# Table entries read four steps at a time, and a group's marks shared between two engines, in a graph kernel

**Profiler page.** The page is one execution under the profiler, slowest core; times in us unless marked ns, Lnnn a source line. Parts: engine busy times, 40 slices in busy tenths (PEclk is TensorE's granted clock), DMA queues, the critical chain, the costliest instruction groups (busy, mean ns, idle before and its releaser), DMA issues.

```text
span 2875.2 us, 60106 instructions
## 1 busy us (share of the span) xinstructions
PE 1737.3 (60%) x13156; PEld 1445.8 (50%) x13157; DVE 1600.4 (56%) x6216; ACT 909.1 (32%) x2495; POOL 1953.8 (68%) x2209
## 2 busy tenths in 40 slices
PE   2764533444468787776888839555565555555554
PEld 1542433333356666665666624355455555555554
DVE  6755211111167677676666677565656665656564
ACT  1621322222256666666777757200000000000000
POOL 0676777777777666665888830377777777777774
PEclk8866655665589999999999979777777777777786
DMA  3022222222244434342333325422222222222225
GB/s 82 24 51 62 50 54 53 53 53 52 52 129 116 109 100 112 99 115 75 91 91 96 97 58 231 158 54 55 54 55 55 54 55 54 55 54 55 54 54 79
DMA packets 388249, 219.26 MB, mean 76 GB/s; under 512 B 275426, under 2 KB 354182, under 8 KB 388006
## 3 DMA queue, kind: packets, MB, share of 16 engines
q1 hardware_dynamic: 335650, 112.14, 17.0%
q0 software_dynamic: 52480, 105.88, 13.2%
HBM read 133.75 MB, written 87.42 MB: 77 GB/s over the span
## 4 chain that ended last, share of the span: by engine, by line
PE 29%; issue 24%; DVE 21%; POOL 15%; DVEq 5%; SPq 2%; DMA 1%; ACT 0%; POOLq 0%; ACTq 0%
PE bank L1431 28%; POOL rows_d L721 14%; DVE onehots L1094 6%; DVE xs L1215 4%; DVEq L411 3%; DVE area L1117 3%; DVE onehots L1207 2%; DVE sc_b L1098 1%; DVE work L991 1%; DVEq L1117 1%; PE bank L1585 1%; SPq L503 1%; DVE cap_b L1107 1%; DVE work L1035 1%; DVEq L1215 0%
## 5 line engine op out<-in xcount | busy, mean ns | idle before, releaser
L721 POOL DMA_INDIRECT rows_d<-area,idx_a x832 | 861.8, 1036 | 338.6 <-issue 309.6
L764 POOL DMA_INDIRECT area<-msg_d,rec_c x808 | 765.0, 947 | 378.4 <-issue 242.8
L1431 PE MATMUL bank<-area,onehots 128*128 128x128 f32 x3232 | 577.6, 356 | 457.0 <-DVE onehots L1207 226.3
L1431 PEld LDWEIGHTS bank<-area,onehots 128*128 128x128 f32 x3232 | 547.5, 266 | 487.8 <-issue 482.9
L1431 PE MATMUL bank<-table,work 128*128 x5430 | 543.3, 235 | 109.9 <-DVE lr_b L1100 59.8
L1431 PEld LDWEIGHTS bank<-table,work 128*128 128x128 bf16 x5430 | 421.0, 100 | 237.4 <-issue 150.8
L1215 DVE TENSOR_TENSOR xs<-xs,bank 128x256 f32 x808 | 338.3, 419 | 230.6 <-PE bank L1431 115.7
L1351 ACT ACTIVATE onehots<-work,cap_b 128x128 f32<-128x128 bf16 x978 | 303.4, 390 | 163.9 <-DVE cap_b L1107 161.9
L1207 DVE TENSOR_SCALAR onehots<-table,rel_c 128x256 f32<-128x256 f32 x808 | 250.4, 371 | 143.5 <-PE bank L1431 126.0
L1431 PE MATMUL bank<-xs,onehots 128*128 128x130 f32 x1956 | 278.9, 296 | 73.7 <-DVE area L1117 71.3
L734 POOL TENSOR_SCALAR work<-iota_cb,rel_b 128x128 bf16<-128x128 bf16 x450 | 262.6, 605 | 76.6 <-issue 38.0
(11 more groups left out here) (214 smaller groups left out, 1412.2 us busy)
## 6 DMA issues: line engine op xcount, KB each, us to landing
xs<-rows_d SPq DMA_DIRECT2D x489, 132.0 KB
msg_d<-area SPq DMA_DIRECT2D x49, 512.0 KB, 2.6
rec_a<-rec_d SPq DMA_DIRECT2D x832, 2.5 KB
rows_d<-area,idx_a POOLq DMA_INDIRECT x832
rec_c<-rec_d SPq DMA_DIRECT2D x808, 2.5 KB
area<-msg_d,rec_c POOLq DMA_INDIRECT x808
out_x<-xs SPq DMA_DIRECT2D x1, 3072.0 KB
xs<-in_x SPq DMA_DIRECT2D x6, 448.0 KB, 6.6
```

Of the source, the lines that this page charges most:

```text
L721: nc.gpsimd.indirect_dma_start(out=rows_d[0:E + TAIL, :], out_offset=bass.IndirectOffsetOnAxis(ap=idx_a[:, j, c:c + 1], axis=0), in_=rows_ ...
L764: nc.gpsimd.indirect_dma_start(out=msg_c[:, g, j, :], out_offset=None, in_=msg_d[:, :], in_offset=bass.IndirectOffsetOnAxis(ap=rec_c[:, g, ...
L1431: return t_.matmul(o, l, r, start=start, stop=stop)
```

**Timings so far.**

| what | value |
|---|---|
| median of 3 runs | 2876.18 us (2875.88 to 2876.23) |
| the profiled execution | 2877.06 us |
| its span | 2875.2 us |
| busy PE / DVE / ACT / POOL | 1737.3 / 1600.4 / 909.1 / 1953.8 us |
| marks of phase 0 (L1084, VectorE) | 88, from 802.0 to 1334.6 us |
| marks of phase 1 (L734, GpSimd) | 450, from 1350.5 to 1669.3 us |

**Task.**

```python
score = W_h_i @ a1 + W_r_h_i_r @ a2 + W_h_j @ a3
lrelu = jnp.where(score > 0, score, ALPHA * score)
edge_e = jnp.exp(-lrelu)
e_rowsum = jax.ops.segment_sum(edge_e, src, num_segments=N)[:, None]
h_local = jax.ops.segment_sum(edge_e[:, None] * W_h_j, src, num_segments=N)
h_local = h_local / e_rowsum          # rows with a zero sum get 1e-12
# second layer, 100000 edges, 8 relation types
msgs = jax.nn.relu(xw[edge_type, src] + bias)
out = jax.ops.segment_sum(msgs, dst, num_segments=x.shape[0])
```

**Patch.** The table entries of four consecutive steps are loaded by one register load (`quad_of`), on SyncE, TensorE and VectorE, in both phases. In phase 0, TensorE and SyncE also load the entries of the two record groups of those four steps together. In phase 1 GpSimd makes four of the six marks of a group and VectorE the other two (`rest_hot`); TensorE and ScalarE wait for both engines' marks. VectorE's loop of phase 1 is one turn shorter, with that turn written out.

```diff
+QUAD = KT // 2
+POOL_HOT = 4
+        def quad_of(engine, side, which, at, ks, per, top):
+            if not ks:
+                return {}
+            values = entries(engine, side, which, (at + ks[0]) * per, len(ks) * per, top)
+            return {k: values[n * per:(n + 1) * per] for n, k in enumerate(ks)}
...
 # SyncE, loads()
                 for k in ks:
+                    if k == ks[0] or k % QUAD == 0:
+                        quad = [n for n in ks if k <= n < k - k % QUAD + QUAD]
+                        o_rows = quad_of(ENG.SP, "s", 0, i * KT + LOAD, [...], GB, E + PARTS * TAIL - TAIL)
+                        if records:
+                            o_recs = quad_of(ENG.SP, "d", 0, (ALONE + 2 + i) * HA, [n // 2 for n in quad if n % 2], GA, E)
...
 # GpSimd, one_hot()
-                for c in range(CB):
+                for c in range(POOL_HOT):
                     last = nc.gpsimd.tensor_scalar(one_b[:, k % HO, c, :], iota_cb[:, :], rel_b[...], None, ALU.is_equal)
...
 # VectorE
+            def rest_hot(i, k):
+                g = i * KT + k
+                dve.wait_ge(b_rel, g + 1)
+                dve.wait_ge(b_onew, g + 1 - HO)
+                for c in range(POOL_HOT, CB):
+                    last = v.tensor_scalar(one_b[:, k % HO, c, :], iota_cb[:, :], rel_b[:, k % 2, c // QB, c % QB:c % QB + 1],
+                                           None, ALU.is_equal)
+                last.then_inc(b_one, 1)
...
-            def add_sums(i, k):
+            def add_sums(i, k, w):
                 g = i * KT + k
-                w = entries(ENG.DVE, "s", 1, g * GB, GB, NW - 1)
...
                 for k in ks:
-                    for d, make in ((ADD, add_sums), (MARK, one_hot), (CAP, cap), (0, score)):
+                    if k == ks[0] or k % QUAD == 0:
+                        w = quad_of(ENG.DVE, "s", 1, i * KT + ADD, [...], GB, NW - 1)
+                    if k in w:
+                        add_sums(i + (k + ADD) // KT, (k + ADD) % KT, w[k])
+                    for d, make in ((MARK, one_hot if phase == 0 else rest_hot), (CAP, cap), (0, score)):
...
 # TensorE
-            def src_scores(i, k):
+            def src_scores(i, k, w):
-                w = entries(ENG.PE, "s", 1, g * GB, GB, NW - 1)
...
                 for k in ks:
+                    if k == ks[0] or k % QUAD == 0:
+                        quad = [n for n in ks if k <= n < k - k % QUAD + QUAD]
+                        w_s = quad_of(ENG.PE, "s", 1, i * KT, [n for n in quad if valid(0, n)], GB, NW - 1)
+                        w_d = quad_of(ENG.PE, "d", 1, (ALONE + i) * HA + AHEAD,
+                                      [n // 2 for n in quad if n % 2 == 0 and records(n // 2)], GA, NW - 1)
```

More of the change, by code:

```diff
@@ L555, in load_records, with load_group @@
                     load_group(i, j)
-            def load_group(i, j):
+            def load_group(i, j, o=None):
                 since(sp, a_idx, (i * HA + j) + 1 - HA)
-                o = entries(ENG.SP, "d", 0, (i * HA + j) * GA, GA, E)
+                if o is None:
+                    o = entries(ENG.SP, "d", 0, (i * HA + j) * GA, GA, E)
                 for c in range(GA):
@@ L590, in _, with load_rows @@
                 sp.wait_ge(a_sent[j], 16 * GA * ALONE)
-            def load_rows(i, k):
+            def load_rows(i, k, o):
                 since(sp, b_sum, (i * KT + k) + 1 - HB)
-                o = entries(ENG.SP, "s", 0, (i * KT + k) * GB, GB, E + PARTS * TAIL - TAIL)
                 for b in range(GB):
@@ L599, in loads @@
             def loads(i, end, ks=range(KT)):
+                records = end == GROUPS[0] and not (isinstance(i, int) and not 0 <= i < BOTH - 2)
                 for k in ks:
[L601 to L605, removed]
+                    if k == ks[0] or k % QUAD == 0:
+                        quad = [n for n in ks if k <= n < k - k % QUAD + QUAD]
+                        o_rows = quad_of(ENG.SP, "s", 0, i * KT + LOAD,
+                                         [n for n in quad if not isinstance(i, int) or i * KT + LOAD + n < end],
+                                         GB, E + PARTS * TAIL - TAIL)
+                        if records:
+                            o_recs = quad_of(ENG.SP, "d", 0, (ALONE + 2 + i) * HA, [n // 2 for n in quad if n % 2], GA, E)
+                    if k % 2 and records:
+                        load_group(ALONE + 2 + i, k // 2, o_recs[k // 2])
+                    if k in o_rows:
+                        load_rows(i + (k + LOAD) // KT, (k + LOAD) % KT, o_rows[k])
             loads(-1, GROUPS[0], range(KT - LOAD, KT))
@@ L1128, in steps_of @@
                 for k in ks:
-                    for d, make in ((ADD, add_sums), (MARK, one_hot), (CAP, cap), (0, score)):
+                    if k == ks[0] or k % QUAD == 0:
+                        w = quad_of(ENG.DVE, "s", 1, i * KT + ADD,
+                                    [n for n in ks if k <= n < k - k % QUAD + QUAD
+                                     and (not isinstance(i, int) or begin <= i * KT + n + ADD < end)], GB, NW - 1)
+                    if k in w:
+                        add_sums(i + (k + ADD) // KT, (k + ADD) % KT, w[k])
+                    for d, make in ((MARK, one_hot if phase == 0 else rest_hot), (CAP, cap), (0, score)):
                         to, slot = i + (k + d) // KT, (k + d) % KT
-                        if (make is not one_hot or phase == 0) and (not isinstance(i, int) or begin <= to * KT + slot < end):
+                        if not isinstance(i, int) or begin <= to * KT + slot < end:
                             make(to, slot)
@@ L1142, in _ @@
             steps_of(BOTH, 0, range(-ADD))
+            steps_of(BOTH - 1, 1, range(KT - MARK, KT))
             steps_of(BOTH, 1)
-            with dve.Fori(BOTH + 1, BOTH + TURNS_B) as i:
+            with dve.Fori(BOTH + 1, BOTH + TURNS_B - 1) as i:
                 steps_of(i, 1)
-            steps.end(BOTH + TURNS_B)
+            steps.end(BOTH + TURNS_B - 1)
+            steps_of(BOTH + TURNS_B - 1, 1)
             steps_of(BOTH + TURNS_B, 1, range(REST_B - ADD))
@@ L1326, in relative @@
                 elif isinstance(i, int):
-                    act.wait_ge(b_one, GROUPS[0])
+                    act.wait_ge(b_one, g - 1)
                     since(act, p_one, g - 1 - GROUPS[0])
@@ L1527, in turn_marks, with pick_rows @@
                 last.then_inc(a_turned, 1)
-            def pick_rows(i, j):
+            def pick_rows(i, j, w=None):
                 p, n = j % 2, i * HA + j
-                w = entries(ENG.PE, "d", 1, n * GA, GA, NW - 1)
+                if w is None:
+                    w = entries(ENG.PE, "d", 1, n * GA, GA, NW - 1)
                 pe.wait_ge(a_oneT, n + 1)
@@ L1574, in turn_one_hot @@
                 g = i * KT + k
[L1575 to L1581, removed]
+                pe.wait_ge(b_one, g + 1)
+                if phase == 1 and not (isinstance(i, int) and i < BOTH):
                     pe.wait_ge(p_one, g + 1 - GROUPS[0])
@@ L1626, in steps_of @@
                     if valid(0, k):
-                        src_scores(i, k)
+                        src_scores(i, k, w_s[k])
                     if valid(SUM, k):
@@ L1630, in steps_of @@
                     if k % 2 == 0 and records(k // 2):
-                        pick_rows(ALONE + i + j // HA, j % HA)
+                        pick_rows(ALONE + i + j // HA, j % HA, w_d[k // 2])
                     if k % 2 and records(k // 2) and not (isinstance(i, int) and i == BOTH - 1):
```

**Outcome.** The kernel now needs 0.52% more time.

The changed kernel takes 2892.78 us (median of 5 runs, 2885.25 to 2893.19), beside 2876.12 us of the kernel before (5 runs): ratio 1.0052, interval 1.0041 to 1.0063. It is slower by half a per cent, where the forecast was 2821 us, faster. The profiled execution took 2893.13 us with a span of 2891.3 us, 16.1 us more than the span before.

The account below looks back on a forecast made before the run. VectorE was to set phase 1's step at 3.94 us, GpSimd being free, and was taken as phase 0's longest engine. Savings of 26 us in phase 1 and 29 us in phase 0 sum to 55 us: 2821 us, range 2792 to 2868.

Parts of the forecast that it names:

- The price of a load: Register loads, both phases: twelve entries estimated at 1.1 us with overhead, a quarter per step; three entries cost VectorE 0.746 us.
- The other side: Register loads: twelve entries from an odd place read singly, 3.0 us, kernel about 2884 us; slower by over 0.2%: 0.10.
- That GpSimd set phase 1: Phase 1: GpSimd's 3.50 us of marks plus 0.71 us make 4.21 us a step; four marks need 3.04 us.
- VectorE's two marks: Phase 1, VectorE: two of six marks add 0.35 us a step; six in one instruction take 0.96 us.
- Phase 1's sum: Phase 1: VectorE's 4.13 - 0.92 + 0.1 + 0.28 + 0.35 = 3.94 us; 0.35 us less in 75 steps, 26 us.
- The slow case: Phase 1, if VectorE's load saves nothing: step 4.13 - 0.1 + 0.35 = about 4.4 us; phase 0 keeps its time.
- Phase 0: Phase 0: VectorE is the longest engine; fewer waits before its additions save 0.33 us in 88 steps, 29 us.
- The 0.33 us a step: Phase 0: 1.1 us gained per pair of steps, 0.4 us estimated back for TensorE's loads ahead of four steps.
- 0.4 us for TensorE's 28 entries in one place: Phase 0, TensorE: loading 28 entries ahead of four steps in one place costs back an estimated 0.4 us.

**Why the prediction was wrong.**

**The main cause.** VectorE's load of twelve entries begins three entries above a multiple of four, and is then read at 229 ns an entry: 2744 ns for four steps, where the four loads of three that it replaces took 4 x 746 = 2984 ns. With only the starts moved to a multiple of four (sixteen entries loaded, twelve used) the load took 1108 ns and the kernel ran at 0.978 of the time before instead of 1.005; with SyncE's starts left as they are and VectorE's moved, 0.977. That one property decides between 2.2% faster and 0.5% slower. It is not a load that became longer than the four it replaces; the saving failed to come, and phase 1 then lost time to two things, each of which was also run alone: one long stop in place of four short ones (the loads alone, 1.0065 of the time before) and two marks on VectorE (the split alone, 1.0062).

**The price of a load, the step that failed.** The prediction took 1.1 us for twelve entries, from TensorE's load of eight in 0.594 us, and so expected 55 us less, 2821 us. The eight-entry loads begin at multiples of eight and could not stand for VectorE's. The other side was named, entries read one by one from an odd start, at 3.0 us for the load and a time near 2884 us, but held less likely; measured were 2744 ns and 2892.78 us. The load of three, dearer than that of eight, was the hint, and the offset of VectorE's index (three groups behind, nine entries) was in the diff. The Trainium skill ("Runtime: NRT & Kernel Launch", "Instruction fetch mechanics") gives about 200 ns a register "even for bulk", for the loads from HBM that the runtime puts around a kernel. This table lies in SBUF: its load of twelve from a start off the multiple of four is near that figure (229 ns an entry), and those of eight to sixteen from a multiple of four are far below it (69 to 74 ns).

**What would have come of a 1.1 us load.** Where VectorE's load did take 1108 ns, the kernel took 62 us less than the kernel before, measured beside it (2808.63 and 2870.9 us), close to the 55 us forecast. That closeness is partly luck: phase 0 gained 50 us where 29 were forecast, and phase 1 gained 18 where 26 were.

**That GpSimd set phase 1.** The prediction read GpSimd's 3.50 us of marks plus 0.71 us as its own 4.21 us a step, and the split as a relief. It was wrong. GpSimd stood idle for a slot freed by ScalarE's weighing, which waits for VectorE: with two of six marks left out altogether the kernel ran at 0.9991 (0.9981 to 1.0000) of the time before, and with the loads of four steps but all six marks on GpSimd, it did a group in 3.80 us between two of VectorE's stops. "Issue" in front of a group did not mean that nothing was awaited; that a wait was there shows in its start, 0.19 us behind the end of ScalarE's weighing step after step.

**VectorE's two marks.** Estimated at 0.35 us; their instructions have a median of 255 ns, and a pair takes 0.41 to 0.62 us. Alone, the split put 16.0 us on phase 1 (318.8 to 334.8 us), since VectorE was already in the ring (the circle of engines that wait for each other's buffers) that set the step, which grew from about 4.2 to 4.5 us. The term was sized about right, but it had nothing to be set against: with aligned loads, phase 1 takes 300.9 us with the split and 300.9 us without it.

**Phase 1's sum.** 3.94 us a step was forecast from a 1.1 us load. With the aligned load it was 4.02 us; as the change stands, 4.64 us. The forecast took VectorE's 4.13 us a step from one pair of additions; over eight steps they stood 4.29 us apart (34.31 us), no less than GpSimd's marks. The slow case was put at 4.4 us a step, and that was too little. Eight steps of about 3.7 us and two loads of 2.74 us make 35.1 us, and the turn took 37.08 us. The rest stands beside two things that the forecast for the slow case also lacked: the end of the turn (a stop of 3.51 in place of 2.90 us) and TensorE's clock. One stop of 3 us every four steps leaves TensorE idle for 3.06 us, and at a granted clock of 0.50 its next twelve matmuls took 2.97 us in place of 1.57, for which VectorE then waited 0.88 us. With a stop of 0.9 us in each step, before, the clock was 0.97 over phase 1; with the long stops it was 0.85. What the clock alone costs was not separated by a run.

**Loads and split together.** The loads alone cost phase 1 25.7 us, the split alone 16.0, both 24.1. They don't add up. The timelines suggest why, and no run separates it: in VectorE's long stop the other engines run dry (TensorE stood still for 3.06 us, ScalarE for 3.48, GpSimd for 4.71), whoever makes the marks, and behind it either VectorE's two marks or, without the split, GpSimd's late ones (TensorE waited up to 1.04 us for them) stand in the next steps.

**Phase 0.** Forecast was a gain of 29 us; the change got 9.4 us of it and the aligned loads 50 us. That VectorE's loads are what counts there was right: with its starts alone moved, phase 0 went from 523.2 to 484.2 us. Its stops ahead of the additions between 820 and 1330 us sum to 96.3 us before, 90.7 us as the change stands and 54.8 us with the aligned loads (to 1285 us), differences that go with most of the two gains. The 0.33 us a step of the forecast is about 0.35 by its own terms, 31 us in all. Its 0.4 us for TensorE's 28 entries in one place was not tested: TensorE did stand still ahead of its turning of the marks 20 times, 22.3 us in all, with such a place ahead of every four steps.

**What to carry to other kernels.**

Before register loads are batched, look at the first index of the batch as well as the count: round it down to a multiple of four and load the few entries more. One long stop in a ring of engines can cost more than the same stop cut in four: with the loads alone, 2.75 us every four steps in place of 2.98 us in four pieces, phase 1 grew by 25.7 us, while phase 0 shrank by 7.6 us. In phase 1 the buffers did not cover the stop and TensorE's clock was lower behind it; how much each weighs is open. An engine that is busy for most of a step and starts each time just behind another engine's end is a follower, and taking work off it gained nothing here.

**What the runs showed of the hardware.**

- A register load from SBUF whose start was a multiple of four took, in the median, 344 ns for four entries (VectorE), 594 ns for eight, 855 ns for twelve (both TensorE) and 1108 ns for sixteen (VectorE); twelve from a start of three above such a multiple took 2744 ns on VectorE and 2498 ns on SyncE. Starts of one or two above it were not tried with twelve.
- The load of three entries is dearer than that of eight on the same engine: 776 and 594 ns on TensorE, 672 and 536 ns on SyncE. It is so whatever its start: VectorE's 163 loads of three lie between 740 and 851 ns, with starts of every remainder.
- The granted clock of TensorE was 0.98 ahead of and 0.50 behind a stop of 3.06 us. Such a slow group also follows a shorter stop at times: in the kernel with the split alone, twelve matmuls took 2.97 us behind 1.03 us of idling, and a turn later 1.61 us behind 1.04 us.
